# C loads five groups behind the B loads, and three decays a step in GpSimd's SBUF ring

**Profile.** One profiled execution on the slowest core, in us unless ns is written; L12 is line 12 of the kernel. 1 busy time (PEld: TensorE's weight loads), 2 busy tenths in 40 slices (PEclk: granted clock), 3 DMA queues, 4 the chain that ended last, 5 costly groups with the idle time before them and its releaser, 6 DMA issues.

```text
span 1428.5 us, 15399 instructions; the slowest of 8 cores (1402.2 to 1428.5 us)
## 1 busy us (share of the span) xinstructions
PE 1099.6 (77%) x4654; PEld 747.4 (52%) x4654; DVE 1140.9 (80%) x953; ACT 1023.7 (72%) x2050; POOL 1141.6 (80%) x677
## 2 busy tenths in 40 slices
PE   4877768788787877777696868897978878788565
PEld 3633445555555555555455455564655555555453
DVE  2411689898989898887889899898989898989993
ACT  0025586878878786868878787878788787878671
POOL 0001798989899998979898999899998989898990
PEclk9887879889798989799798989898999899998878
DMA  8143527180915255170705234251507051423302
GB/s 248 54 153 64 109 40 123 15 155 1 139 31 112 57 70 100 37 133 9 161 1 116 53 82 101 69 114 39 143 10 170 4 142 35 105 60 76 89 10 90
DMA packets 74514, 118.55 MB, mean 83 GB/s; under 512 B 7104, under 2 KB 55360, under 8 KB 74048
## 3 DMA queue, kind: packets, MB, share of 16 engines
q1 hardware_dynamic: 73344, 114.37, 37.0%
q10 hardware_dynamic: 1088, 3.21, 0.8%
HBM read 107.65 MB, written 9.90 MB: 82 GB/s over the span
## 4 chain that ended last, share of the span: by engine, by line
DVE 25%; ACT 24%; issue 19%; POOL 11%; PE 10%; DMA 2%; DVEq 0%; SPq 0%; POOLq 0%; ACTq 0%
DVE mamba_ps L948 18%; ACT mamba_ps L790 8%; POOL dbx L1017 8%; DVE hs L948 5%; ACT hc L772 4%; PE mamba_ps L563 3%; POOL hc L1025 2%; DVE hc L955 2%; ACT hc L760 2%; DMA b_all<-bc_scratch 2%; ACT x L833 2%; PE mamba_ps L550 1%; PE mamba_ps L696 1%; ACT L841 1%; ACT L840 1%
## 5 line engine op out<-in xcount | busy, mean ns | idle before, releaser
L1017 POOL TENSOR_TENSOR dbx<-dtx,b_all 128x784 f32<-128x784 f32 x512 | 936.5, 1856 | 117.2 <-DVE hs L948 56.0
L948 DVE TENSOR_TENSOR_SCAN mamba_ps<-mamba_ps,dbx 128x784 f32<-128x784 f32 x384 | 682.3, 1784 | 58.1 <-POOL dbx L1017 54.6
L790 ACT ACTIVATE mamba_ps<-dt,w 128x392 f32<-128x392 f32 x1024 | 562.2, 588 | 206.0 <-DVE hc L955 173.3
L696 PE MATMUL mamba_ps<-ident,hc 128*128 128x128 f32 x1728 | 273.6, 299 | 90.9 <-ACT ytr L853 57.1
L948 DVE TENSOR_TENSOR_SCAN hs<-mamba_ps,dbx 128x784 f32<-128x784 f32 x128 | 228.3, 1784 | 100.8 <-ACT mamba_ps L790 89.9
L696 PEld LDWEIGHTS mamba_ps<-ident,hc 128*128 128x128 f32 x1728 | 221.5, 154 | 159.1 <-ACT ytr L853 68.3
L955 DVE TENSOR_TENSOR hc<-mamba_ps,c_all 128x512 f32<-128x512 f32 x304 | 209.7, 690 | 34.7 <-DVE mamba_ps L948 0.5
L563 PE MATMUL mamba_ps<-x,taps 128*128 128x392 f32 (+3 forms) x512 | 184.1, 504 | 10.5 <-ACT x L807 10.5
L1025 POOL TENSOR_TENSOR hc<-hs,c_all 128x512 f32<-128x512 f32 x128 | 158.7, 1240 | 0.0
L563 PEld LDWEIGHTS mamba_ps<-x,taps 128*128 128x128 f32 x512 | 98.8, 201 | 72.5 <-ACT x L807 13.6
L550 PE MATMUL mamba_ps<-u,w 128*128 128x392 f32 x256 | 104.8, 547 | 36.8 <-ACT x L807 32.0
(11 more groups left out here) (93 smaller groups left out, 1031.2 us busy)
## 6 DMA issues: line engine op xcount, KB each, us to landing
b_all<-bc_scratch SPq DMA_DIRECT2D x128, 392.0 KB, 7.9
c_all<-bc_scratch SPq DMA_DIRECT2D x128, 256.0 KB, 9.3
utok<-u_image SPq DMA_DIRECT2D x16, 392.0 KB
y_scratch<-ytok SPq DMA_DIRECT2D x16, 256.0 KB, 2.4
w<-in_w SPq DMA_DIRECT2D x2, 1932.0 KB, 10.4
u_image<-uo SPq DMA_DIRECT2D x7, 448.0 KB, 2.6
xb<-in_x ACTq DMA_DIRECT2D x2, 896.0 KB, 21.8
part<-u_image SPq DMA_DIRECT2D x1, 1792.0 KB, 10.5
```

The source lines that it names most:

```text
L696: ins = nc.tensor.matmul(y_ps[:, c * 128:(c + 1) * 128], hc[n % HC_RING][:, e * NEEDED + c * 128:e * NEEDED + (c + 1) * 128], ident[:, :], ...
L790: ins = nc.scalar.activation(decay[g % 2][:, e * T:(e + 1) * T], blk(dt[t % 2], j), ACT.Exp, scale=w[scan_of(t)][:, c:c + 1])
L948: nc.vector.tensor_tensor_scan(dst, h, dbx[n % BX_RING][:, :], 0.0, ALU.mult, ALU.add).then_inc(scan_done, 1)
L1017: nc.gpsimd.tensor_tensor(view(dbx[n % BX_RING], 0, [[T, 2], [1, T]]), view(dtx, j * T, [[0, 2], [1, T]]), view(b_all, 2 * g * T, [[T, 2], ...
```

**Old kernel.**

- time, median of 3 runs: 1423.97 us (1416.47 to 1426.36)
- profiled execution, its own time: 1430.29 us
- span of its slowest core: 1428.5 us
- busy: VectorE, GpSimd: 1140.9 us, 1141.6 us (80% each)
- busy: TensorE, ScalarE: 1099.6 us (77%), 1023.7 us (72%)
- 512 scans on VectorE: 682.3 + 228.3 us, 1784 ns each
- 512 dBx on GpSimd: 936.5 us, 1856 ns each
- 128 weighings on GpSimd: 158.7 us, 1240 ns each
- 304 weighings on VectorE: 209.7 us, 690 ns each
- B and C loads: 128 of 392 KB, 128 of 256 KB; 7.9 and 9.3 us from issue to landing
- chain that ended last: VectorE 25%, ScalarE 24%, issue 19%, GpSimd 11%, TensorE 10%

**Computes.**

```python
xpad = jnp.pad(x, ((0, 0), (D_CONV - 1, 0), (0, 0)))
xc = conv_b + sum(xpad[:, k:k + L, :] * conv_w[:, k] for k in range(D_CONV))
x = silu(xc)
xdbl = x @ xp_w.T
dt = softplus(xdbl[..., :DT_RANK] @ dt_w.T + dt_b)
Bm, Cm = xdbl[..., DT_RANK:DT_RANK + D_STATE], xdbl[..., DT_RANK + D_STATE:]
dA = exp(dt[..., None] * A)                       # the decays
dBx = (dt * x)[..., None] * Bm[:, :, None, :]
h = dA * h + dBx                                  # the scan, over L
y = einsum('bdn,bn->bd', h, c) + x * Dp           # states weighed by C and summed
y = (y * silu(z)) @ out_w.T
```

**Modification.** C's load of group g is issued after B's load of group g + 5, where it stood right behind B's load of group g. GpSimd weighs slots 3, 6, 10, 13, 14, 19, 20, 27 of a step, where it weighed 2, 3, 6, 11, 14, 17, 20, 27. Its ring `hs` has four places for two. In slots 13, 14 and 19 (EARLY) ScalarE writes the decays into the place of that ring and VectorE scans there in place; all other decays go to the two places in PSUM in turn. SiLU is done in slot 14 for 13, and the x_proj and the first two dt projections are one slot later.

```diff
-    "xp": (13, 15), "y0": (13, None), "dt0": (14, 16), "dt1": (14, 16), "dt2": (17, 18), "dt3": (19, 19),
+    "y0": (13, None), "xp": (14, 15), "dt0": (15, 16), "dt1": (15, 16), "dt2": (17, 18), "dt3": (19, 19),
-SILU_AT = 13
+SILU_AT = 14
-BX_RING, HC_RING, HS_RING = 4, 7, 2
+BX_RING, HC_RING, HS_RING = 4, 7, 4
-POOL_AT = (2, 3, 6, 11, 14, 17, 20, 27)
+POOL_AT = (3, 6, 10, 13, 14, 19, 20, 27)
+EARLY = (13, 14, 19)
+C_BEHIND = 5
+def in_psum(n):
+    steps, rest = divmod(n + 1, SLOTS)
+    return n + 1 - steps * len(EARLY) - sum(k < rest for k in EARLY)
+def bank_before(n):
+    at = in_psum(n) - 2
+    m = n - 2
+    while m >= 0 and (m % SLOTS in EARLY or in_psum(m) > at):
+        m -= 1
+    return m
-        decay_at = lambda g: g % 2 * 1024
-        decay = [ps[:, i * 1024:i * 1024 + 2 * T] for i in range(2)]
+        decay_at = lambda n: (in_psum(n) - 1) % 2 * 1024
...
-                    for g in range(GP):
-                        upto(sp, dbx_ready, SLOTS * t + g + 1 - GP)
-                        (load B of group g)
-                        upto(sp, hc_ready, so_far("dve", SLOTS * t + g - GP))
-                        upto(sp, pc_ready, so_far("pool", SLOTS * t + g - GP))
-                        (load C of group g)
+                    for k in range(GP + C_BEHIND):
+                        if k < GP:
+                            upto(sp, dbx_ready, SLOTS * t + k + 1 - GP)
+                            (load B of group k)
+                        g = k - C_BEHIND
+                        if g >= 0:
+                            upto(sp, hc_ready, so_far("dve", SLOTS * t + g - GP))
+                            upto(sp, pc_ready, so_far("pool", SLOTS * t + g - GP))
+                            (load C of group g)
...
                 def decays(n):
-                    if n >= 2:
-                        if weigher(n - 2) == "act":
-                            pack(n - 2)
-                            act.wait_ge(packed_ready, so_far("act", n - 2))
-                        elif weigher(n - 2) == "pool":
-                            act.wait_ge(scan_done, n - 1)
-                        else:
-                            act.wait_ge(hc_ready, so_far("dve", n - 2))
+                    if n >= 2 and weigher(n - 2) == "act":
+                        pack(n - 2)
+                    if n % SLOTS in EARLY:
+                        q = so_far("pool", n) - 1
+                        upto(act, pc_ready, q + 1 - HS_RING)
+                        dst = hs[q % HS_RING][:, :]
+                    else:
+                        m = bank_before(n)
+                        if m >= 0 and weigher(m) == "act":
+                            act.wait_ge(packed_ready, so_far("act", m))
+                        elif m >= 0 and weigher(m) == "pool":
+                            act.wait_ge(scan_done, m + 1)
+                        elif m >= 0:
+                            act.wait_ge(hc_ready, so_far("dve", m))
+                        dst = ps[:, decay_at(n):decay_at(n) + 2 * T]
                     for e in range(2):
-                        ins = nc.scalar.activation(decay[g % 2][:, e * T:(e + 1) * T], blk(dt[t % 2], j), ACT.Exp, ...)
+                        ins = nc.scalar.activation(dst[:, e * T:(e + 1) * T], blk(dt[t % 2], j), ACT.Exp, ...)
...
                 def scan(n):
-                    h = decay[g % 2]
+                    h = ps[:, decay_at(n):decay_at(n) + 2 * T]
...
                         dst = hs[q % HS_RING][:, :]
+                        if n % SLOTS in EARLY:
+                            h = dst
                     nc.vector.tensor_tensor_scan(dst, h, dbx[n % BX_RING][:, :], 0.0, ALU.mult, ALU.add).then_inc(scan_done, 1)
```

**Effect.** Slower: a run takes 1.9% more time than it did.

The changed kernel takes 1453.7 us (median of 4 runs, 1449.6 to 1460.1), the kernel before 1425.2 us beside it. The ratio is 1.019, with a 95% interval of 1.0141 to 1.024: slower by 1.9%, where 1398 us had been forecast. Some executions of each kernel ran longer, with a lower granted clock on the cores of one die; the ratios and medians of this document leave them out.

What follows compares the result with a forecast made beforehand. The prediction took VectorE to pace the stage, idling mostly for ScalarE's decays. From 1424 us it took off 10 for the early decays and 16 for B loads and ring, giving 1398 us, range 1370 to 1421.

Steps and rivals of the forecast that it cites:

- VectorE sets the pace and waits for ScalarE's decays: Whole stage: VectorE paces it, most of its idle time spent waiting for ScalarE's decays, 89.9 us, about 5.6 a step.
- Two more scans, 3.5 us, cover the SiLU change: Slots 13 and 14: VectorE's two scans against ScalarE's two decays (2.2 us) and a copy; about 0.8 of 3.14 us gained.
- At slot 19, where softplus is near, 0.1 us gained: Slot 19: one more scan (1.8 us) against one more decay and a copy (1.6 us), some 0.1 us gained.
- Behind SiLU one decay in place of two covers x_proj: Behind SiLU: only one decay instead of two covers x_proj on TensorE, which may take back part of the 0.8 us.
- the strongest way to the other side: ScalarE stalls 1.1 us on x_proj before decay 16, C loads late: 1440 us; slower by over 1% given 0.09.
- B loads ahead, and a ring of four places, bring 1 us a step, 16 us: B loads no longer queue behind waiting C loads, and four places remove ring waits: 1 us a step, 16 us.

**Why the prediction was wrong.**

**What made the kernel slower.** The main cause is an order of work on TensorE, which the forecast put at nothing: the change moves the turning back of y0, two small groups of matmuls, from behind x_proj to ahead of it. With y0 put back behind x_proj, and all else as changed, the kernel took 1427.5 us, a ratio of 1.0068 (1.0023 to 1.0113) to the kernel before, where the changed one has 1.019 (1.0141 to 1.024). With that order alone, the kernel before took 1446.2 us, a ratio of 1.0195 (1.0141 to 1.025).

What the order changes is TensorE's clock. Take the stretch from x_proj's end to the last dt projection, 128 times on eight cores. Its mean granted clock is 0.97 before and 0.78 in the changed kernel, 0.79 with the order alone, and 0.97 with y0 behind x_proj. x_proj and the first dt projection start no later behind what they wait for (0.05 us behind SiLU, 1.33 us behind x_proj), but the dt projections' median went from 488 to 592 ns. Softplus waits for the last of them, and VectorE for the decays: 61.4 us in all, against 24.3 us with y0 behind. Four or eight matmuls that compute nothing, put on TensorE while ScalarE copies x_proj's rows, brought that clock back to 0.89. The ratios were 1.0128 (1.0033 to 1.0223) and 1.0133 (1.008 to 1.0186), half of the order's loss by the best estimate, though these intervals overlap with the changed kernel's. In one step read TensorE pauses 0.74 us where y0 had been, and the clock behind is 0.62 in place of 1.00. The pause is a part of the cause only: in nearly half of the steps the clock was high during x_proj and fell behind it, and there the matmuls that fill the pause helped little. Why it fell later there stays open.

**Why the rest brought no gain.** With the order mended the kernel still isn't faster than before. A scan with both inputs in SBUF and GpSimd's products hold each other up: 3231 ns in place of 1784, 48 times, 69.5 us. With GpSimd held idle during those scans they took 1783 ns. The early decays do save waits, and with y0 behind x_proj they bring 24 us net (1454.3 us without them). But GpSimd's weighings were moved to the slots 13, 14 and 19, and SiLU and x_proj one slot on. Without early decays, and with y0 behind x_proj, that costs 39 us beside the kernel with only the new loads. Of 37.5 us more waits there, 20.8 are for decays and 16.7 for y turned back on TensorE, mostly y0, which stands a slot later. A reading of the profile, not tested: VectorE has only scans in the slots 13 and 14, 3.5 us of work beside the table change, where it had weighings as well, 5 us. Which of the moves costs what wasn't run by itself.

The account in points of 1% of the kernel before: loads -0.4, new slots +2.7, early decays -1.7, y0 ahead +1.2, together the 1.9 measured but for rounding. Each is the difference between two kernels one step apart, so the sum is no check of its own, and by their intervals the last three are each uncertain by 0.7 to 1 point. The slots are the largest single term, but they came with the early decays, and the two together cost 1.0.

**Point by point.**

- *VectorE sets the pace and waits for ScalarE's decays.* Right: 90.9 us of waits before, and the waits moved with every experiment.
- *Two more scans, 3.5 us, cover the SiLU change, at 2.2 us of decays for ScalarE; a gain of 0.8 us a step, and with the other slots 10 us in all.* This is the first step that failed: early decays and new slots together cost 1.0 points, 14 us. The scans' time was taken from scans with one input in PSUM. In a step read in the trace the two took 6.76 us. The gap behind SiLU shrank from 3.14 to 0.29 us, far more than forecast, but the time went into the scans: a wait became work. And the moves of SiLU and of GpSimd's weighings, which the sum had at nothing, are the 39 us above.
- *At slot 19, where softplus is near, 0.1 us gained.* Wrong sign: the gap behind softplus grew from 1.88 to 3.75 us in the step read. Softplus waits for the dt projections, which the sum left out; their clock is the main cause above.
- *Behind SiLU one decay in place of two covers x_proj.* Right and small: ScalarE waited 1.12 us in the step read. The forecast had it as the strongest way to the other side, 1440 us together with late C loads. The place was near, the mechanism wasn't: the dt projections' matmuls themselves became slower (548 to 667 ns on average, while x_proj's went from 716 to 645), by an order in a line of the diff that the forecast didn't price.
- *B loads ahead, and a ring of four places, bring 1 us a step, 16 us.* The mechanism was right: GpSimd's 51.2 us of waits for B went to none. The size was off: with the new loads alone the ratio was 0.9964 (0.9915 to 1.0014), 5 us, and the interval holds zero. The ring wasn't run alone; the 3.7 us of waits for a place in it are gone. A late C, 5 to 10 us, takes part of it back.

**What to carry to other kernels.**

Where a small piece of work fills TensorE's wait for another engine, moving it can cost more than its own time: compare the granted clock behind such a place before and after. Before an operand moves from PSUM to SBUF, ask whether VectorE then reads both inputs from SBUF while GpSimd works, and price the instruction near their sum (3366 ns here, for 1780 and 1853 alone). A table of slots is read entry by entry: here the order of two entries, in the kernel before, cost as much as the whole change.

**What the runs showed of the hardware.**

- A scan of 128x784 with both inputs in SBUF takes 1780 ns alone and 3366 ns (medians) while GpSimd multiplies tensors in SBUF, and GpSimd's product of the same size took up to 3376 ns in place of 1853. Scans with the decays in PSUM took 1784 ns beside a busy GpSimd.
- Moving 1 us of matmuls from behind x_proj to ahead of it took the mean granted clock of the stretch behind x_proj from 0.97 to 0.79, and the kernel to a ratio of 1.0195 (1.0141 to 1.025).
- Four or eight matmuls that compute nothing, in a pause of 0.74 us that came 5 us behind an idle stretch of 2.8 us, took that clock from 0.78 to 0.89. Where x_proj had run at 1.2 GHz, four took it from 0.80 to 0.99; where it had run at 2.4 GHz, from 0.76 to 0.80.
